# Layer 0's sum over edges: products added to the block's row in place, half of the one-hots on ScalarE

**Profile.** The page is one execution under the profiler, slowest core; times in us unless marked ns, Lnnn a source line. Parts: engine busy times, 40 slices in busy tenths (PEclk is TensorE's granted clock), DMA queues, the critical chain, the costliest instruction groups (busy, mean ns, idle before and its releaser), DMA issues. The chain is left out here.

```text
span 4441.9 us, 56033 instructions
## 1 busy us (share of the span) xinstructions
PE 2583.6 (58%) x10078; PEld 1680.6 (38%) x10079; DVE 2897.9 (65%) x5983; ACT 1649.6 (37%) x4237; POOL 2232.5 (50%) x2263
## 2 busy tenths in 40 slices
PE   0499856766666661000388886666356565666653
PEld 0255433434333330000266663443244444444432
DVE  4544445555555556999788886766366566666657
ACT  2244333333333332321166664343233434343443
POOL 4322267777777770000144442221677777777751
PEclk9999978778777775555699998997677777676776
DMA  6366699999999993000377771000666666666652
GB/s 203 121 259 264 258 318 310 315 310 316 313 314 311 315 312 97 0 0 0 116 229 230 228 230 57 18 17 18 154 189 187 193 187 193 186 190 189 190 150 88
DMA packets 577883, 841.19 MB, mean 189 GB/s; under 512 B 137539, under 2 KB 472271, under 8 KB 570917
## 3 DMA queue, kind: packets, MB, share of 16 engines
q0 software_dynamic: 128272, 451.36, 31.9%
q1 hardware_dynamic: 443056, 382.08, 27.5%
q10 hardware_dynamic: 6430, 6.43, 0.5%
HBM read 549.59 MB, written 291.24 MB: 189 GB/s over the span
## 5 line engine op out<-in xcount | busy, mean ns | idle before, releaser
L1911 POOL DMA_INDIRECT g_rows<-x1t,srci x880 | 854.4, 971 | 286.8 <-issue 254.7
L991 POOL DMA_INDIRECT rows<-kv,kvi x880 | 838.3, 953 | 286.7 <-issue 244.4
L1037 PE MATMUL psD<-qs,hot 128*128 x1760 | 698.1, 523 | 257.5 <-DVE prod L1078 202.6
L1078 DVE TENSOR_TENSOR prod<-rows,psD 128x256 f32<-128x256 f32 x880 | 363.9, 418 | 482.7 <-DMA rows<-kv,kvi 375.5
L2065 PE MATMUL g_psM<-g_rows,g_hot 128*128 128x264 f32 x1760 | 572.4, 480 | 76.3 <-DVE g_rows L2183 69.4
L1329 POOL TENSOR_TENSOR wv<-vrows,wgt 128x1024 f32<-128x1024 f32 x110 | 209.8, 1907 | 779.2 <-DVE vhot L1447 778.4
L1037 PEld LDWEIGHTS psD<-qs,hot 128*128 128x128 f32 x1760 | 381.1, 251 | 524.8 <-issue 306.8
L1424 PE MATMUL psM<-wv,vhot 128*128 128x260 f32 x1760 | 431.2, 394 | 77.8 <-DVE run L1443 65.0
L1057 ACT ACTIVATE off<-psB,npiota 128x256 f32<-128x256 f32 x440 | 207.3, 471 | 688.0 <-PE psB L1028 685.6
L2065 PEld LDWEIGHTS g_psM<-g_rows,g_hot 128*128 128x128 f32 x1760 | 391.0, 234 | 170.5 <-issue 92.9
L1424 PEld LDWEIGHTS psM<-wv,vhot 128*128 128x128 f32 x1760 | 323.0, 191 | 185.9 <-DVE run L1443 138.0
(11 more groups left out here) (412 smaller groups left out, 4373.4 us busy)
## 6 DMA issues: line engine op xcount, KB each, us to landing
val_v<-rows SPq DMA_DIRECT2D x220, 512.0 KB, 5.0
vrows<-val_v SPq DMA_DIRECT2D x220, 512.0 KB
sums_v<-g_run SPq DMA_DIRECT2D x110, 528.0 KB, 3.7
g_drow<-drow_v SPq DMA_DIRECT2D x55, 512.0 KB
rows<-kv,kvi POOLq DMA_INDIRECT x880, 5.3
g_rows<-x1t,srci POOLq DMA_INDIRECT x880
g_ndt<-nodeb SPq DMA_DIRECT2D x440, 6.0 KB
hs<-hsort SPq DMA_DIRECT2D x51, 130.0 KB, 2.1
```

The lines of the kernel that those rows point to most:

```text
L991: nc.gpsimd.indirect_dma_start(out=rows[:, k], out_offset=None, in_=table, in_offset=bass.IndirectOffsetOnAxis(ap=index[:, i * SLOTS + k:i ...
L1037: nc.tensor.matmul(psD[:, k % 4, 0:cols], hot[:, t % 2, j * P:(j + 1) * P], node[:, ds(blk[t], 1)].rearrange("p o d -> p (o d)"), start=Tr ...
L1078: ins = nc.vector.tensor_tensor(prod[:, k % 4], rows[:, k, 0:D], psD[:, k % 4, 0:D], ALU.mult)
L1911: nc.gpsimd.indirect_dma_start(out=rows[:, i % NBUF, k, 0:ROW1], out_offset=None, in_=dr["x1t"], in_offset=bass.IndirectOffsetOnAxis(ap=v[ ...
```

**Old kernel.**

| engine | busy in the span, us | busy from 2186 to 2694 us |
|---|---|---|
| TensorE, matmuls | 2583.6 | 431.21 |
| TensorE, weight loads | 1680.6 | 323.00 |
| VectorE | 2897.9 | 434.57 |
| ScalarE | 1649.6 | 306.98 |
| GpSimd | 2232.5 | 209.79 |

**Computes.**

```python
# layer 0, in short: w is the softmax weight of an edge and head
hsum = segment_sum(w[:, :, None] * val_e, seg, num_segments=n * r)
t = hsum.reshape(n, r, out_dim).sum(1) / nrel[:, None]
```

**Change tried.** VectorE adds each product straight to the block's row of `acc`, which is selected by a block number that VectorE loads into a register. `run`, its scaling by `same` and ScalarE's copies are gone; `acc` is cleared at the start by GpSimd. The additions of a turn's second half are put between VectorE's other operations of the next turn. ScalarE makes the one-hots of groups 2 and 3, in two buffers `far`, and VectorE those of groups 0 and 1. GpSimd starts its second weighing when VectorE has done the weighing of group 2.

```diff
 # ScalarE
-                def keep(i, visits):
-                    if visits[0] % 4 == 0:
-                        act.load(regs, v["blk"][0:1, ds(i * V8 + visits[0], 4)])
-                    for t in visits:
...
-                        act.wait_ge(run_done, V + 5)
-                        act.wait_ge(kept, V + V8)
-                        nc.scalar.copy(acc[:, ds(blk, 1)].rearrange("p o d -> p (o d)"), run[:, t]).then_inc(kept, 1)
+                def places(i, u):
+                    g = NG // 2 + u
                     for k in range(GS):
+                        ins = nc.scalar.activation(far[:, u, k], c["iota"][:], ACT.Abs, scale=-1.0, bias=v["dr"][:, ds(i * SLOTS + (g * GS + k), 1)])
                     ins.then_inc(far_done, 1)
+                    act.wait_ge(far_done, i * 2 + u + 1)
                     act.wait_ge(m_done, i * V8 + 2 * g + 2)
+                    nc.scalar.activation(hot[:, g * GS:(g + 1) * GS], far[:, u], ACT.Relu, bias=1.0, scale=-1.0).then_inc(late_hot, 1)
+                with act.Fori(0, NI) as i:
+                    beside(i, 0)
+                    beside(i, 1)
+                    places(i, 0)
+                    beside(i, 2)
+                    places(i, 1)
+                    beside(i, 3)
 # GpSimd
+                nc.gpsimd.memset(acc[:], 0.0).then_inc(zeroed, 1)
                 pool.wait_ge(w_out, CT)
                 with pool.Fori(0, NI) as i:
+                    pool.wait_ge(hot_done, i * 2 + 1)
+                    weigh(pool, nc.gpsimd, i, 1)
+                    pool.wait_ge(wv_done[0], (i + 1) * (NG // 2) + 2)
+                    weigh(pool, nc.gpsimd, i, 3)
 # TensorE
-                        pe.wait_ge(run_done, i * V8 + t + 1)
+                        pe.wait_ge(added, i * V8 + t + 1)
 # VectorE
+                def blocks(i, t):
+                    dve.load(regs, v["blk"][0:1, ds(i * V8 + t, 4)])
                 def add(i, t):
                     V = i * V8 + t
+                    blk = dve.snap(regs[t % 4], min_val=0, max_val=NB - 1)
                     dve.wait_ge(m_done, V + 1 + V8)
-                    dve.wait_ge(run_done, V + 4)
-                    dve.wait_ge(kept, V + 1)
-                    nc.vector.scalar_tensor_tensor(out=run[:, t, 0:width], in0=run[:, (t - 1) % V8, 0:width], scalar=v["same"][:, ds(V, 1)],
-                                                   in1=psM[:, t % 4, 0:width], op0=ALU.mult, op1=ALU.add).then_inc(run_done, 1)
+                    dve.wait_ge(added, V + 4)
+                    own = acc[:, ds(blk, 1), 0:width].rearrange("p o d -> p (o d)")
+                    nc.vector.tensor_tensor(own, own, psM[:, t % 4, 0:width], ALU.add).then_inc(added, 1)
                 def turn(i, first=False):
+                    weigh(dve, nc.vector, i, 0)
+                    if not first:
+                        blocks(i - 1, 4)
+                        add(i - 1, 4)
+                    places(i, 0)
+                    if not first:
+                        add(i - 1, 5)
+                    places(i, 1)
+                    if not first:
+                        add(i - 1, 6)
+                    weigh(dve, nc.vector, i, 2)
+                    if not first:
+                        add(i - 1, 7)
+                    blocks(i, 0)
+                    for t in range(4):
+                        add(i, t)
```

More of the change, by code:

```diff
@@ L1313, in sum_messages @@
         hot = sb("vhot", [P, SLOTS, P])
-        far = sb("vfar", [P, GS, P])
-        run = sb("run", [P, V8, MSG])
+        far = sb("vfar", [P, 2, GS, P])
         psW = tmp.enter_context(nc.psum_tensor(f"psW{L}", [P, 2, 1024], F32))
@@ L1320, in sum_messages @@
         wv_done = [sem("wv_even_"), sem("wv_odd_")]
-        w_tr, w_out, ww_done, hot_done, far_done, last_hot, m_done, run_done, kept = map(sem, (
-            "w_tr", "w_out", "ww_done", "vhot_done", "vfar_done", "vhot_last", "m_done", "run_done", "sum_kept"))
+        w_tr, w_out, ww_done, hot_done, far_done, late_hot, m_done, added, zeroed = map(sem, (
+            "w_tr", "w_out", "ww_done", "vhot_done", "vfar_done", "vhot_late", "m_done", "added", "sum_zeroed"))
         NG = SLOTS // GS
@@ L1349, in _ @@
             def _(act):
-                act.sem_inc(kept, V8)
                 act.wait_ge(w_out, CT)
@@ L1356, in beside @@
                     nc.scalar.copy(wv[:, g * GS:(g + 1) * GS, D:width], w[:, ts(i * NG + g, GS)]).then_inc(ww_done, 1)
-                regs = [act.alloc_register(f"sblk{t}") for t in range(4)]
-                def keep(i, visits):
-                    if visits[0] % 4 == 0:
-                        act.load(regs, v["blk"][0:1, ds(i * V8 + visits[0], 4)])
-                    for t in visits:
-                        V = i * V8 + t
-                        blk = act.snap(regs[t % 4], min_val=0, max_val=NB - 1)
-                        act.wait_ge(run_done, V + 5)
-                        act.wait_ge(kept, V + V8)
-                        nc.scalar.copy(acc[:, ds(blk, 1)].rearrange("p o d -> p (o d)"), run[:, t]).then_inc(kept, 1)
@@ L1370, in places @@
-                def places(i):
-                    g = NG - 1
+                def places(i, u):
+                    g = NG // 2 + u
                     for k in range(GS):
-                        ins = nc.scalar.activation(far[:, k], c["iota"][:], ACT.Abs, scale=-1.0, bias=v["dr"][:, ds(i * SLOTS + (g * GS + k), 1)])
+                        ins = nc.scalar.activation(far[:, u, k], c["iota"][:], ACT.Abs, scale=-1.0, bias=v["dr"][:, ds(i * SLOTS + (g * GS + k), 1)])
                     ins.then_inc(far_done, 1)
-                    act.wait_ge(far_done, i + 1)
+                    act.wait_ge(far_done, i * 2 + u + 1)
@@ L1396, in _ @@
                 pool.sem_inc(wv_done[1], NG // 2)
+                nc.gpsimd.memset(acc[:], 0.0).then_inc(zeroed, 1)
                 pool.wait_ge(w_out, CT)
                 with pool.Fori(0, NI) as i:
-                    for g in range(1, NG, 2):
-                        pool.wait_ge(hot_done, i * (NG - 1) + min(g + 1, NG - 1))
-                        weigh(pool, nc.gpsimd, i, g)
+                    pool.wait_ge(hot_done, i * 2 + 1)
+                    weigh(pool, nc.gpsimd, i, 1)
+                    pool.wait_ge(wv_done[0], (i + 1) * (NG // 2) + 2)
+                    weigh(pool, nc.gpsimd, i, 3)
             @block.tensor
@@ L1415, in _ @@
                         if t % 2 == 0:
-                            if t // 2 < NG - 1:
-                                pe.wait_ge(hot_done, i * (NG - 1) + t // 2 + 1)
+                            if t // 2 < NG // 2:
+                                pe.wait_ge(hot_done, i * 2 + t // 2 + 1)
                             else:
-                                pe.wait_ge(last_hot, i + 1)
+                                pe.wait_ge(late_hot, i * 2 + t // 2 - 1)
                             pe.wait_ge(wv_done[t // 2 % 2], (i + 1) * (NG // 2) + t // 4 + 1)
                             pe.wait_ge(ww_done, i * NG + t // 2 + 1)
-                        pe.wait_ge(run_done, i * V8 + t + 1)
+                        pe.wait_ge(added, i * V8 + t + 1)
                         for j in range(2):
@@ L1433, in _ @@
                                           psW[:, t % 2].rearrange("p (h c) -> p h c", c=P)[:, 0:nh, 0:CW]).then_inc(w_out, 1)
-                dve.sem_inc(run_done, 3)
-                nc.vector.memset(run[:], 0.0).then_inc(run_done, 1)
+                dve.sem_inc(added, 4)
                 dve.wait_ge(w_out, CT)
+                dve.wait_ge(zeroed, 1)
+                regs = [dve.alloc_register(f"sblk{t}") for t in range(4)]
+                def blocks(i, t):
+                    dve.load(regs, v["blk"][0:1, ds(i * V8 + t, 4)])
                 def add(i, t):
                     V = i * V8 + t
+                    blk = dve.snap(regs[t % 4], min_val=0, max_val=NB - 1)
                     dve.wait_ge(m_done, V + 1 + V8)
-                    dve.wait_ge(run_done, V + 4)
-                    dve.wait_ge(kept, V + 1)
-                    nc.vector.scalar_tensor_tensor(out=run[:, t, 0:width], in0=run[:, (t - 1) % V8, 0:width], scalar=v["same"][:, ds(V, 1)],
-                                                   in1=psM[:, t % 4, 0:width], op0=ALU.mult, op1=ALU.add).then_inc(run_done, 1)
+                    dve.wait_ge(added, V + 4)
+                    own = acc[:, ds(blk, 1), 0:width].rearrange("p o d -> p (o d)")
+                    nc.vector.tensor_tensor(own, own, psM[:, t % 4, 0:width], ALU.add).then_inc(added, 1)
                 def places(i, g):
@@ L1465, in _ @@
                     turn(i)
-                for t in range(V8 - 4, V8):
+                blocks(NI - 1, 4)
+                for t in range(4, V8):
                     add(NI - 1, t)
```

**Predicted.** TensorE was to bound layer 0's sum at 7.54 us a turn, taken as 7.85: 55 x (9.2 - 7.85) = 74 us, less some 5 for clearing, is 69 off 4450, giving 4381 us, range 4352 to 4422.

**Outcome.** New time over old: 0.996, so close to no change.

The changed kernel takes 4431.98 us, the median of five runs (4428.48 to 4437.99), beside 4451.19 us of the kernel before in the same measurement. The ratio is 0.996, 95% interval 0.9948 to 0.9973: faster by about 0.4%, some 19 us, where 69 were forecast; the time lies above the range of 4352 to 4422 us. The profiled execution took 4430.3 us.

A forecast was written before the change was run, and what follows sets the result against it.

The forecast's parts named there:

- 7.85 had been forecast: Layer 0's sum: a turn of eight products, repeated 55 times, was to take 7.85 us instead of 9.2.
- 2.44 us a turn for its two weighings: Layer 0's sum, VectorE: two weighings a turn, taken at 1221 ns each from the profile before.
- 7.2 us in all: VectorE's busy time a turn in layer 0's sum: 2.44 weighings, 1.39 one-hots and 3.36 additions.
- the limit passes to TensorE: Layer 0's sum: TensorE's 32 matmul passes, 7.54 us a turn, were to set the pace, VectorE close behind.
- the spreading frees the banks earlier: Layer 0's sum: spread additions release PSUM banks earlier, though product 3 still waits for the addition behind the second weighing; no size.
- the 5 us put down for clearing the accumulator: At the start: clearing the accumulator was to cost some 5 us, taken off the 74 us saved.
- a small margin: Layer 0's sum: the turn was taken as 7.85 us, above TensorE's limit of 7.54 us.
- the 418 estimated from another product: VectorE's two-operand addition from PSUM, likened to a 256-element product at 418 ns; eight save about 0.5 us a turn.
- VectorE does one one-hot group less: Layer 0's sum: one one-hot group leaves VectorE, saving 0.695 us a turn.
- the forecast of about 5 us: ScalarE in layer 0's sum: losing eight copies and gaining one one-hot group, it stays near 5 us a turn.
- The feared price of the additions in place and the register loads: Counter-case in layer 0's sum: unhidden register loads and in-place read after write cost VectorE some 2 us a turn; slower 0.05.
- The forecast's own sum for that case: Counter-case of unhidden register loads and in-place read after write: kernel time put at about 4470 us.

**Why the prediction was wrong.**

**The main cause.** The change was forecast to save 69 us and saved about 19, because its new order puts VectorE's second weighing beside GpSimd's first. VectorE's weighing multiplies two tensors in SBUF. In the kernel before, GpSimd's weighings fell between VectorE's additions, and each of VectorE's took 1.22 us. With the additions spread out and GpSimd started after the first one-hot group, the second weighing took 2.59 us; a turn took 8.90 us where 7.85 had been forecast. Three runs show it. With that weighing's weights read from PSUM, in the same order and with the same GpSimd work beside it, it took 1.21 us, the turn 8.08 us and the kernel 4397.97 us (0.9875 of before, 0.9858 to 0.9891). With the additions put back in one block and GpSimd's first weighing started after both one-hot groups, as before, and everything else of the change kept, a turn took 8.12 us and the kernel 4400.51 us (0.988, 0.986 to 0.99). With one wait of GpSimd moved in the kernel before, so that the two weighings run side by side there too, VectorE's took 2.87 us and the kernel 4545.9 us, 2.05% slower (1.88 to 2.22). The Trainium skill, GPSIMD Engine Reference, section Key points, says that GpSimd shares its SBUF interfaces with VectorE and contends with instructions that have two SBUF inputs; the traces agree, with 2.59 us for two SBUF inputs beside 1.21 us for one.

**Which step failed.** The sum gave VectorE 2.44 us a turn for its two weighings, taken over from the rows of before, and 7.2 us in all. The two weighings took 3.81 us (209.8 us over 55 turns). The forecast that the limit passes to TensorE, at 7.54 us a turn, fell with it: in the turn read VectorE was idle for 0.64 of 8.90 us. The mean of an instruction was carried into another order without asking what runs beside it there. The statement that the spreading frees the banks earlier looked only at what the additions release, and not at what they had kept apart: a block of additions, one input in PSUM, was the time in which GpSimd could run freely. The trace before had a sign of it, a one-hot group of VectorE of 2.39 us instead of 0.68 beside a GpSimd weighing at the stage's start.

**How the missing 50 us divide.** With VectorE's second weighing reading its weights from PSUM, a turn went from 8.90 to 8.08 us: the collision of the two weighings is 55 x 0.82 = 45 us. From 8.08 us to the 7.85 forecast are another 55 x 0.23 = 13 us, and the 5 us put down for clearing the accumulator, which did not come, go the other way: 45 + 13 - 5 = 53 us by one turn of each trace, against the 50 missing. From the first product to its end the stage shrank alike, from 490.9 us in the changed kernel to 446.4 us (2188.6 to 2635.02) with the weights from PSUM; the times themselves differ by 34 us, 4431.98 to 4397.97, and by their ratios to the kernel before, 0.996 and 0.9875, by 38 us; the runs of one kernel lie up to 16 us apart. The 0.82 us is less than the 1.37 us by which the weighing was stretched, as VectorE then waits for products instead (0.36 and 0.54 us ahead of two additions).

**The rest, 8.08 instead of 7.85 us.** This is read from the trace and was not tried by itself. With the weights from PSUM neither VectorE nor TensorE is busy all the time; a chain through GpSimd sets the turn. GpSimd's first weighing starts at 2455.79 and takes 2.31 us, TensorE continues with the third product at 2458.43, the fourth addition starts at 2460.68, the next weighing of VectorE at 2461.32, the first one-hot group at 2462.80, and GpSimd follows it some 0.4 us later: 8.08 us. The prediction took the larger of two busy times and a small margin; it had no term for this chain. The profile puts TensorE's wait down to an addition that ended at 2458.15, but that one frees the bank of the product after; TensorE goes on 0.33 us behind the end of GpSimd's first weighing here (2458.10), in the changed kernel (2458.19, 2458.52) and with the additions in blocks (2461.17, 2461.50).

**What held.** An addition with two inputs takes 420 ns, against the 418 estimated from another product. VectorE does one one-hot group less. ScalarE, with twice the one-hots and no copies, was busy 4.2 us a turn (231.64 us from 2188 to 2679 us) and did not bind; the forecast of about 5 us named rows that show nothing of ScalarE. The accumulator was cleared while the weights were still being loaded and transposed (10.88 us from 2165.97), and the first product came at 2188.41 us in both kernels: no cost, where 5 us had been put down. The feared price of the additions in place and the register loads, some 2 us a turn, did not come: with both still there and only the order put back, a turn took 8.12 us, against 9.16 before. The forecast's own sum for that case was off too: 7.2 us and 2 us more are the 9.2 us a turn of before, so some 4450 to 4455 us, not 4470.

**What to carry to other kernels.**

When GpSimd computes beside VectorE, an instruction's time belongs to the order in which it was measured. Before operations are moved, mark in the timeline when GpSimd runs and which VectorE instructions then have two SBUF inputs; keep for that time those with an input in PSUM. An unchanged line whose mean rises after a change elsewhere, or a maximum far above the median, is where to look first.

**What the runs showed of the hardware.**

Where an instruction of VectorE with two SBUF inputs and a weighing of GpSimd met in these traces, they were not slowed evenly; whichever came second was held. The weighing of VectorE that began at 2456.68 had 1.51 us of GpSimd's run ahead of it (to 2458.19) and lost 1.37 us. Where VectorE was first, GpSimd lost: the one-hot group that began at 2455.74, 0.13 us ahead of GpSimd, kept its 0.68 us, and GpSimd's weighing took 2.32 instead of 1.90 us. It still took 2.31 us with the weights from PSUM (4.21 us for two, 1.90 of them the second), where that one-hot group was its only neighbour with two SBUF inputs. What the second one lost was what the first still had to run, less 0.13 to 0.15 us, in all of these: 1.37 of 1.51 us here, 1.65 of 1.79 us with the two weighings made to meet in the kernel before, 0.18 of 0.32 us with the additions in blocks, and 0.42 of 0.55 us for GpSimd behind the one-hot group. So the price of such a meeting can be estimated from a timeline.

Additions and weighings with one input in PSUM lost nothing beside GpSimd: 0.42 and 1.21 us.
